# A grouped matmul on one core: W's first piece in two halves over both queues, and A loaded later

**Profiler page.** How to read it: one execution, slowest core, us unless ns; L and a number is a source line. 1 busy time by engine, 2 the same in 40 slices (tenths; PEclk the granted TensorE clock), 3 DMA queues, 4 the chain that set the end, 5 groups by cost and what they waited for, 6 DMA issues and landing times.

```text
span 1512.7 us, 28893 instructions
## 1 busy us (share of the span) xinstructions
PE 1487.0 (98%) x6534; PEld 1228.5 (81%) x6535; DVE 1017.2 (67%) x645; ACT 513.6 (34%) x786; POOL 1074.1 (71%) x655
## 2 busy tenths in 40 slices
PE   4999999999999999999999999999999999999998
PEld 3888888888888888888888888888888888888887
DVE  6683977959672589786676277977759419788511
ACT  2433333333333333333333333333333333333332
POOL 2565877768785787776777577776777667787753
PEclk9999999999999999999999999999999999999999
DMA  8796999979794698997978578988889758898443
GB/s 162 165 223 145 206 192 194 219 165 200 157 204 110 149 209 178 184 198 162 199 167 187 120 164 175 211 183 185 181 178 188 155 129 177 189 196 189 118 111 86
DMA packets 290918, 261.33 MB, mean 173 GB/s; under 512 B 19032, under 2 KB 211544, under 8 KB 290904
## 3 DMA queue, kind: packets, MB, share of 16 engines
q10 hardware_dynamic: 114432, 174.11, 50.1%
q1 hardware_dynamic: 176472, 87.07, 31.2%
HBM read 227.56 MB, written 33.55 MB: 173 GB/s over the span
## 4 chain that ended last, share of the span: by engine, by line
PE 93%; DMA 2%; issue 2%; POOL 1%; ACTq 0%; DVE 0%; ACT 0%; SPq 0%; POOLq 0%; DVEq 0%
PE z_ps L757 29%; PE z_ps L749 29%; PE z_ps L748 29%; PE z_ps L783 2%; PE out_ps L769 2%; PE out_ps L766 2%; PE out_ps L767 2%; DMA a_full<-in_L_cond_weights 1%; DMA x_nat<-in_x 1%; POOL x_low L275 1%; POOL z_low L281 0%; POOL a_full L286 0%; DMA ids_row<-in_itok_B 0%; ACTq L204 0%; DVE w_turn L586 0%
## 5 line engine op out<-in xcount | busy, mean ns | idle before, releaser
L748 PE MATMUL z_ps<-w_high,x_high 128*128 x1984 | 771.9, 389 | 0.1
L749 PE MATMUL z_ps<-w_low,x_high 128*128 x1984 | 771.8, 389 | 0.0
L275 POOL TENSOR_TENSOR x_low<-x_turn,x_high 128x1024 fp32r<-128x1024 f32 x244 | 620.3, 2562 | 32.8 <-ACT x_high L348 32.6
L616 DVE STREAM_TRANSPOSE x_turn<-x_nat 128x1024 f32<-128x1024 f32 x246 | 290.9, 1219 | 427.7 <-DMA x_nat<-in_x 427.2
L757 PE MATMUL z_ps<-w_high,x_low 128*128 x1984 | 469.9, 389 | 0.0
L748 PEld LDWEIGHTS z_ps<-w_high,x_high 128*128 128x128 f32 x1984 | 372.5, 188 | 77.7 <-issue 0.5
L757 PEld LDWEIGHTS z_ps<-w_high,x_low 128*128 128x128 f32 x1984 | 372.5, 188 | 77.2
L749 PEld LDWEIGHTS z_ps<-w_low,x_high 128*128 128x128 f32 x1984 | 372.5, 188 | 77.2
L281 POOL TENSOR_TENSOR z_low<-z_raw,z_high 128x512 fp32r<-128x512 f32 x127 | 167.9, 1322 | 218.5 <-ACT z_high L355 218.5
L363 ACT ACTIVATE out_sb<-out_ps 128x512 f32<-128x512 f32 x128 | 76.8, 600 | 599.5 <-PE out_ps L769 557.7
L348 ACT ACTIVATE x_high<-x_turn 128x1024 fp32r<-128x1024 f32 x248 | 251.9, 1060 | 48.3 <-DVE x_turn L616 45.7
(11 more groups left out here) (94 smaller groups left out, 305.9 us busy)
## 6 DMA issues: line engine op xcount, KB each, us to landing
x_nat<-in_x ACTq DMA_DIRECT2D x492, 256.0 KB, 5.2
w_nat<-in_L_cond_weight SPq DMA_DIRECT2D x316, 256.0 KB, 7.6
out<-out_sb ACTq DMA_DIRECT2D x128, 256.0 KB, 5.4
a_full<-in_L_cond_weights ACTq DMA_DIRECT2D x128, 64.0 KB, 5.4
x_nat<-in_x SPq DMA_DIRECT2D x64, 64.0 KB, 2.0
x_nat<-in_x ACTq DMA_DIRECT2D x32, 64.0 KB, 4.2
w_nat<-in_L_cond_weight ACTq DMA_DIRECT2D x4, 256.0 KB, 4.9
ids_row<-in_itok_B SPq DMA_DIRECT2D x1, 16.0 KB, 3.0
```

The lines of the kernel that those rows point to most:

```text
L275: nc.gpsimd.tensor_tensor(x_low[s][:, half], x_turn[:, half], x_high[s][:, half], ALU.subtract)\
L616: nc.vector.transpose(x_turn[:].rearrange("p (k a c) -> p k a c", a=QUAD, c=SQ)[:, blocks], x_nat[:].rearrange("p (a k c) -> p k a c", a=Q ...
L748: nc.tensor.matmul(z_ps[s][:], xs, w_high[:, ds(at + k * NC, NC)], start=(k == 0), stop=False)
L749: nc.tensor.matmul(z_ps[s][:], xs, w_low[:, ds(at + k * NC, NC)], start=False, stop=False)
```

**Old kernel.**

- measured, median of 3: 1515.49 us
- the profiled execution: 1514.5 us, span 1512.7 us
- PE (TensorE matmul) busy: 1487.0 us (98%)
- DVE / ACT / POOL busy: 1017.2 / 513.6 / 1074.1 us
- DMA, mean: 173 GB/s, 261.33 MB
- granted TensorE clock, mean: 0.998

**Computes.**

```python
# x (32, 128, 2048); L0_cond_weights (16, 128, 128); L1_cond_weight (8, 2048, 2048); all float32
def reference(x, itok_B_0_15, itok_B_3_7, L0_cond_weights, L1_cond_weight):
    A = L0_cond_weights[itok_B_0_15]               # one 128x128 matrix per sequence, ids 0..15
    x = x + einsum('bct,bcd->bdt', x, A)
    W = L1_cond_weight[itok_B_3_7]                 # one 2048x2048 matrix per sequence, ids 3..7
    return x + einsum('bsi,boi->bso', x, W)
```

**Modification.** W's first piece (512 output rows by 512 inputs) comes in two halves of 256 output rows. ACT's queue loads the first half and two of the four parts of the second, the SyncE queue the other two. The transpose, the rounding and w_low of this piece go by the same halves, and the first sequence's matmuls on it write 256 columns of PSUM each, 24 of them instead of 12. The SyncE queue no longer waits for W's first piece before its next loads of x, and it takes the fourth sequence's first quarter over from ACT. The loads of the first two A matrices move from behind piece 0 to behind piece 1, the work on A to the last pieces of the ramp, and the load of the third A from behind piece 2 to behind piece 3.

```diff
+        def load_first_half(eng, row, h, quads, loaded):
+            chunk = rows[ds(row, NC), :].rearrange("(a p) i -> p a i", p=SQ)
+            some = slice(h * OA // 2, (h + 1) * OA // 2)
+            for j in quads:
+                eng.dma_start(w_nat[0][j * SQ:(j + 1) * SQ, :].rearrange("p (a f) -> p a f", f=PF)[:, some],
+                              chunk[:, some, j * XF:j * XF + PF]).then_inc(loaded, DMA)
...
@@ sync
             load_x_quarter(sp, 0, 0, seqs[0], FORTH)
-            row0 = first_row(sp)
+            load_first_half(sp, row0, 1, BACK[2:], w_loaded[0])
             seqs[2] = first_seq(sp, 2)
-            sp.wait_ge(w_loaded[0], QUAD * DMA)
             load_x_quarter(sp, 0, 2, seqs[2], FORTH)
+            load_x_quarter(sp, 0, 3, first_seq(sp, 3), FORTH)
...
@@ gpsimd
+                    if (m, s) == (PIECES - 1, 1):
+                        a_rest(0, 0)
+                        add_eye(1, 1)
-                if m == 0:
+                if m == PIECES - 2:
                     add_eye(0, 1)
-                if m == 1:
-                    a_rest(0, 0)
-                    add_eye(1, 1)
...
@@ scalar
-            load_piece(act, 0, first_row(act), BACK)
+            row0 = first_row(act)
+            load_first_half(act, row0, 0, BACK, w_first_loaded)
+            load_first_half(act, row0, 1, BACK[:2], w_loaded[0])
...
+            def round_first(h, i):
+                part = slice(i * HALF, (i + 1) * HALF)
+                columns = slice(h * NC // 2, (h + 1) * NC // 2)
+                return nc.scalar.activation(w_high[:, part].rearrange("p (r o) -> p r o", o=NC)[:, :, columns],
+                                            w_turn[0][:, part].rearrange("p (r o) -> p r o", o=NC)[:, :, columns], COPY)
...
                 if m == 0:
                     round_x_quarter(m, 0)
+                    for h in range(2):
+                        for i in range(2):
+                            if (h, i) == (1, 1):
+                                act.wait_ge(w_turned, 3)
+                            else:
+                                act.wait_ge(w_first_turned, 2 * h + i + 1)
+                            done = round_first(h, i)
...
+                    round_x_quarter(m, 1)
+                    load_x_quarter(act, 1, 1, seqs[1], BACK)
+                    round_x_quarter(m, 2)
+                    round_x_quarter(m, 3)
+                    seqs[3] = first_seq(act, 3)
+                    load_x_quarter(act, 1, 3, seqs[3], BACK)
+                    continue
...
+                if m == PIECES - 1:
+                    take_a(0, 0)
...
-                if m == 0:
+                if m == 1:
                     act.wait_ge(tables_made, 2)
                     load_a(0, 0)
                     load_a(1, 1)
-                if m == 1:
-                    take_a(0, 0)
-                if m == 2:
+                if m == PIECES - 1:
                     act.wait_ge(a_split, 1)
                     load_a(2, 0)
...
@@ vector
+            turn_x_quarter(0, 0)
+            dve.wait_ge(w_first_loaded, QUAD * DMA)
+            add_identity(0, 0, 0)
+            turn_first(0, 0).then_inc(w_first_turned, 1)
+            turn_first(0, 1).then_inc(w_first_turned, 1)
+            dve.wait_ge(w_loaded[0], QUAD * DMA)
+            turn_first(1, 0).then_inc(w_first_turned, 1)
+            turn_first(1, 1).then_inc(w_turned, 1)
+            turn_x_quarter(0, 1)
+            dve.wait_ge(w_first_rounded, 2)
+            low_first(0).then_inc(w_first_low, 1)
+            dve.wait_ge(w_rounded, 2)
+            low_first(1).then_inc(w_ready, 1)
+            turn_x_quarter(0, 2)
+            turn_x_quarter(0, 3)
...
@@ tensor
+            def first_by_half(xs, ws, h, k0, k1, start=False):
+                columns = slice(h * NC // 2, (h + 1) * NC // 2)
+                for k in range(k0, k1):
+                    nc.tensor.matmul(z_ps[0][:, columns], xs[0][:, k * P:(k + 1) * P],
+                                     ws[:, k * NC + h * NC // 2:k * NC + (h + 1) * NC // 2],
+                                     start=(start and k == 0), stop=False)
...
             for h in range(2):
-                high_high(0, 0, (h,))
-                low_high(0, 0, (h,))
+                pe.wait_ge(w_first_rounded, 2 * h + 1)
+                first_by_half(ramp_high, w_high, h, 0, KP // 2, start=(h == 0))
...
+                first_by_half(ramp_high, w_high, h, KP // 2, KP)
+                pe.wait_ge(xq_split, 1)
+                first_by_half(ramp_low, w_high, h, 0, KP)
             high_high(0, 1)
-            high_low(0, 0)
+            pe.wait_ge(w_first_low, 1)
+            first_by_half(ramp_high, w_low, 0, 0, KP)
             low_high(0, 1)
+            pe.wait_ge(w_ready, 1)
+            first_by_half(ramp_high, w_low, 1, 0, KP)
             high_low(0, 1)
```

More of the change, by code:

```diff
@@ L138, in build @@
         w_loaded = [sem(f"w_loaded{s}") for s in range(2)]
+        w_first_loaded = sem("w_first_loaded")
+        w_first_turned = sem("w_first_turned")
+        w_first_rounded = sem("w_first_rounded")
+        w_first_low = sem("w_first_low")
         w_diag = sem("w_diag")
@@ L212, in _ @@
             sp.dma_start(expert_i[:], bass.AP(adapter.tensor, 0, [[0, CHUNKS], [1, B], [1, 1]])).then_inc(own_loaded, DMA)
+            sp.wait_ge(first_known, 1)
+            row0 = first_row(sp)
             sp.wait_ge(first_known, 2)
@@ L394, in _ @@
             act.wait_ge(first_known, 1)
-            load_piece(act, 0, first_row(act), BACK)
+            row0 = first_row(act)
+            load_first_half(act, row0, 0, BACK, w_first_loaded)
+            load_first_half(act, row0, 1, BACK[:2], w_loaded[0])
             act.wait_ge(first_known, 2)
-            seqs = {s: first_seq(act, s) for s in (1, 3)}
+            seqs = {1: first_seq(act, 1)}
             load_x_quarter(act, 0, 1, seqs[1], BACK)
@@ L402, in round_w @@
                 if h == 0:
-                    act.wait_ge(w_half_turned, m + 1)
+                    act.wait_ge(w_half_turned, m)
                 else:
@@ L418, in _ @@
                     round_x_quarter(m, 0)
+                    for h in range(2):
[5 more added lines that the diff above has]
+                            done = round_first(h, i)
+                            if (h, i) == (1, 1):
+                                done.then_inc(w_rounded, 2)
+                            else:
+                                done.then_inc(w_first_rounded, 1)
+                    round_x_quarter(m, 1)
[5 more added lines that the diff above has]
+                    continue
                 round_w(m, 0)
-                if m > 0:
-                    round_x_quarter(m, 0)
+                round_x_quarter(m, 0)
                 round_w(m, 1)
+                if m == PIECES - 1:
+                    take_a(0, 0)
                 for s in range(1, RAMP):
                     round_x_quarter(m, s)
-                    if m == 0 and s == 1:
-                        load_x_quarter(act, 0, 3, seqs[3], BACK)
                     if s in seqs and m < PIECES - 1:
                         load_x_quarter(act, m + 1, s, seqs[s], BACK)
-                if m == 0:
+                if m == 1:
                     act.wait_ge(tables_made, 2)
@@ L635, in low_half, with turn_first, low_first @@
                                                w_high[:, at:at + HALF], ALU.subtract)
-            for m in range(PIECES):
-                if m == 0:
-                    turn_x_quarter(m, 0)
+            def turn_first(h, i):
+                some, part = slice(h * OA // 2, (h + 1) * OA // 2), slice(i * KP // 2, (i + 1) * KP // 2)
+                nat = w_nat[0][:].rearrange("p (a r c) -> p r a c", r=KP, c=SQ)
+                turned = w_turn[0][:].rearrange("p (r a c) -> p r a c", r=KP, c=SQ)
+                return nc.vector.transpose(turned[:, part, some], nat[:, part, some])
+            def low_first(h):
+                columns = slice(h * NC // 2, (h + 1) * NC // 2)
+                low, turned, high = (t[:, 0:KP * NC].rearrange("p (r o) -> p r o", o=NC)[:, :, columns]
+                                     for t in (w_low, w_turn[0], w_high))
+                return nc.vector.tensor_tensor(low, turned, high, ALU.subtract)
+            turn_x_quarter(0, 0)
[13 more added lines that the diff above has]
+            turn_x_quarter(0, 3)
+            for m in range(1, PIECES):
                 dve.wait_ge(w_loaded[m % 2], (m // 2 + 1) * (QUAD * DMA))
@@ L645, in _ @@
                 turn(m, 0, KP // 2).then_inc(w_half_turned, 1)
-                if m > 0:
-                    turn_x_quarter(m, 0)
+                turn_x_quarter(m, 0)
                 turn(m, KP // 2, KP).then_inc(w_turned, 1)
-                if m == 0:
-                    turn_x_quarter(m, 1)
                 low_half(m, 0)
-                if m > 0:
-                    turn_x_quarter(m, 1)
+                turn_x_quarter(m, 1)
                 low_half(m, 1).then_inc(w_ready, 1)
```

(39 more changed lines are left out.)

**Forecast.** TensorE, busy for 98% of the span, was taken to bound the kernel; 4.5 to 6 us from the A part and 1.5 to 2 us net from the early start made 6.5 us together, so 1509.0 us, range 1506.0 to 1512.5.

**After the run.** Run time stayed within half a per cent, down by 0.29%.

The changed kernel takes 1511.28 us (median of 9 runs, 1510.25 to 1512.31) against 1515.57 us of the kernel before on the same chips (9 runs). The ratio is 0.9971, with a 95% interval of 0.9962 to 0.9980: 4.3 us faster. The profiled execution took 1511.18 us, with a span of 1509.3 us; the one before had 1514.5 and 1512.7 us. The two traces are thus 3.3 us apart, a microsecond less than the medians; leads read from them are uncertain by about as much.

The account below looks back on a forecast made before the run.

Parts of the forecast that it names:

- The A part of the ramp: Ramp, 30 to 40 us: moving A's work and loads later removes POOL's 6.63 us wait; 4.5 to 6 us gained.
- The 28 missing matmuls: Ramp: 18 matmuls ran from 30 to 40 us, 46 in the next 10 us; at 10/46 us each, 6.1 us.
- The first matmul: Kernel start, 18.10 us: 0.75 instead of 1.25 MB needed saves some 2.3 us, half a transpose and rounding about 1 us.
- What the start is worth: First sequence: late second half and 24 matmuls and weight loads for 12 leave 1.5 to 2 us net.
- What comes behind the ramp: After the ramp: no stage is short of operands, so the ramp's gain should reach the end unchanged.
- The other side: Ramp: x loads delay W's halves, extra weight loads and late A cost 2 us, new supply wait: 1519 us; slower 0.03.

**Why the prediction was half right: the ramp gained more, and the steps behind it gave most of it back.**

The kernel became 4.3 us faster (1515.57 to 1511.28 us, ratio 0.9971, interval 0.9962 to 0.9980), where 6.5 us were forecast (1509.0 us). The main cause of the measured size: the ramp is 9.1 us shorter, and 6.7 us of that are lost again within the next five steps, because ScalarE rounds the sixth sequence's late x and issues another load ahead of the z that TensorE waits for. (Each step has three out_ps matmuls; here and below, the first of a step's three is meant.) The part behind the ramp, from the out_ps matmul of the first step to that of the sixth, took 35.19 us before and 41.91 us after. With ScalarE's order changed at that one place, on the changed kernel, it took 36.47 us, and the whole kernel 1508.67 us. That is 2.6 us less than without it, and not 5.4 us, since the new order costs something of its own later: put alone on the kernel before, it made it 1.7 us slower (1516.60 against 1514.87 us).

**The A part of the ramp: right.** The prediction said that POOL stood 6.63 us waiting for A with an x_low queued behind it, and that moving A would return 4.5 to 6 us. The return shows in the ramp: with the A part alone on the kernel before, that is with A's loads and work moved and W's first piece left whole, it was 5.9 us shorter; with it undone on the changed kernel, the wait for x_low was back at 3.20 us. By the medians the A part alone gained only 1.4 us of the kernel's time (1514.05 against 1515.44 us), for the reason below. The clock had its share: before, the 3 us behind that stall ran at a granted 0.50. (The 28 missing matmuls, at the 0.227 us of a full-speed step, are 6.4 us rather than 6.1; a window's count includes those that only reach into it.)

**The first matmul: right.** Some 3.3 us were forecast, 2.3 from half of W and 1 from half of its transpose and rounding. It came 3.5 us earlier, at 14.58 instead of 18.10 us: W's first rows were at hand 2.55 us earlier (12.78 instead of 15.33 us), and the rest is 0.97 us.

**What the start is worth: too small.** The prediction took the 3.3 us down to 1.5 to 2 us net, for the twelve extra matmuls with their weight loads and for a second half that comes late. With the halves and their load order alone the ramp was 3.5 us shorter, so that up to the first step's out_ps matmul the whole head start was kept. The kernel took 1512.44 against 1515.44 us, 3.0 us less; in its trace the lead was 1.5 us at the sixth step's out_ps matmul and 2.5 us from the ninth step's on. The extra matmuls were cheap where they ran: the first four of 256 columns and the next four are 1.09 us apart (14.58 to 15.67 us), 0.27 us each, and the following four 0.86 us, 0.215 us each; the full-width ones at this place stood 0.43 us apart before (19.09 to 19.94 us for two).

**What comes behind the ramp: wrong, and this is the step that failed.** The prediction said that no stage behind the ramp was short of operands, since only 1 us of TensorE's waits lay there, and that the ramp's gain should reach the end unchanged. A missing wait does not show how much slack there is. The third step's z_high was done only 1.08 us ahead of the matmul that reads it. Ahead of it in ScalarE's order stand the rounding of the sixth sequence's x and four DMA issues (1.80 us). That x was transposed 3.4 us earlier after the change, and ScalarE, which had come to it late before, now stood waiting for it 3.23 us. So z_high was done 5.1 us earlier (70.96 instead of 76.03 us), while TensorE was 9.1 us earlier: less the slack, that makes 2.9 us, and the third step's out_ps matmul came 7.27 us behind the second step's, where it had been 4.30. So a wait of 2.80 us for z_high and one of 0.56 us for z_low appeared, and behind them the granted clock was 0.69 from 70 to 74 us and 0.50 from 74 to 78 us, with 11 matmuls in 4 us where there had been 19. The Trainium skill, page "PSUM — Partial Sum Buffer", section "Engine vs sequencer instructions", calls ScalarE's queue strictly first in, first out. The trace agrees: z_high started at 70.36 us, although its z had been complete before 58.53 us and its buffer was free when the second step's last out_ps matmul ended, at 64.6 us; with the new order it started at 65.99 us.

**The clock's share of the loss.** The waits sum to 3.4 us, the loss is 6.7 us; the other 3.3 us are matmuls at half clock: from the third step's out_ps matmul to the fourth's it took 9.94 us instead of 6.18, and only 0.56 us of that is a wait. The share is not fixed. With the sixth sequence's x in 4 large loads a wait of 3.27 us was followed by a clock of 0.70 and then 0.87 in the same windows, and the same stretch took 8.16 us. The Trainium skill, page "TensorE: Matmul & The Clock Gate", section "What's actually happening", gives two levels, 1.2 GHz for an idle engine and 2.4 GHz for a busy one. The trace agrees: the windows read 0.50 behind the wait and 1.00 later, and with ScalarE's order changed the clock stayed at 1.00 through the same windows.

**The rivals.** The other side as the prediction saw it, extra x loads holding up both halves so that the first matmul stays near 18 us, did not occur: the traffic is over 200 GB/s almost without a gap and the halves arrived in time. One part of it did come: a new supply wait in place of POOL's, but for a z behind ScalarE's late x and not for late A. Late A as the cause of the new wait was the strongest rival afterwards. The A part alone seemed to bear it out (1514.05 us, a wait of 4.12 us). But with A just as late and only ScalarE's order changed, that kernel took 1511.68 us with no such wait, and the changed kernel 1508.67 us. As the new order alone, on the kernel before, gained nothing, it is a cure for this loss and no gain by itself.

**What stays open.** Why the sixth sequence's x arrives when it does is not settled. Loading it by 4 large DMAs instead of 16 small ones left its last transpose where it was (ended at 66.3 against 66.1 us) and the time too (1510.89 us), but it also had W's next piece issued 5.5 us sooner. How much of the loss is the late x and how much the four DMA issues behind it is not separated, as the new order moved both. With ScalarE's new order some waits of about 1 us remain, which I did not pursue. 1.0 us of the final lead in the traces comes from two later steps of the kernel before, one with a wait of 0.27 us for z_low at 127.19 us, one with a matmul that started just behind a rounding of x at 118.94 us; no run tests why the changed kernel is free of them. Another 1.0 us separates the traces (3.3 us) from the medians (4.3 us).

The forecast of 1509.0 us thus came out near the measurement with two errors that partly cancel: the ramp's gain was 9.1 instead of 6.5 us, and its loss 6.7 us instead of none. That the time fell into the range of 1506.0 to 1512.5 us is in part luck.

**What to carry to other kernels.**

When a stage is shortened, look at the first steps behind it as well: for each operand that TensorE reads there, take how long before its matmul it was ready, and compare that slack with the gain, since a wait that does not show yet appears when the slack is used up. On an engine that works in a fixed order, put what the bottleneck reads next ahead of work on inputs that may be late, and ahead of DMA issues. Where the granted clock falls behind a TensorE wait, count the slow stretch as well; here it doubled the cost. And an order that cures such a wait can bring smaller ones elsewhere, so measure it in the whole kernel.

**What the runs showed of the hardware.**

In the changed kernel a TensorE wait of 2.8 us, and 0.56 us soon after it, cost 6.7 us in all: the granted clock was 0.50 from 74 to 78 us, without any further wait in it. In the kernel with 4 large loads a wait of 3.27 us was followed by 0.70 from 70 to 74 us and 0.87 from 74 to 78 us. Two waits of about a microsecond, 1.06 and 1.08 us in the changed kernel with ScalarE's new order, left it at 1.00.

Splitting a matmul by columns was nearly free at the start of the kernel. Matmuls of 256 columns went 0.215 us apart there and those of 512 columns 0.43 us, in proportion to their columns, although the windows rows there, shown below for the kernel after and the kernel before, read a granted clock of 1.00; by the distance alone it is the pace of the stretches at 0.50 (0.43 us between the matmuls at 73.38 and 73.81 us), and not that of those at 1.00 (11.56 us for a step of 51 matmuls, 0.227 us each). No run tells what the split costs at the faster pace.

```profile
14.50:18.00 3.50, 3.42 (x15) 3.42 (x16) 2.06 (x4) 2.01 (x4) 0.44 (x1) 1.00 1.11 230
...
18.00:20.00 2.00, 1.90 (x5) 1.55 (x6) 2.00 (x3) 1.58 (x2) 0.32 (x1) 1.00 0.86 234
```
